# A graph network's layer ends: statistics moved between the last groups, zeroing moved to GpSimd, first dense products moved between the rows

## The diff under test

Four edits. The scaling and statistics of chunk `f` (`finish`) are placed after the group from which no edge can reach it any more: after groups 116, 117, ... 127 for chunks 0 to 11; the last chunk stays behind all groups. The zeroing of the sums moves to GpSimd for the second and third layer. In those layers up to 28 dense products of the first column chunk are placed ahead of the rows of chunks 4 to 10, four each. The identity products of a chunk's own rows move from after tile 0 to before tile 48.

```diff
+    final_after = [-(-(-(-(512 * (c + 1) + E - N) // P) - T1) // GRP) - 1 for c in range(NCH)]
...
             for l in range(3):
+                if l:
+                    for c, (c0, cw) in enumerate(CH):
+                        pool.wait_ge(rows_done, NCH * l + c + 1)
+                        G.memset(acc[:, c0:c0 + cw], 0.0).then_inc(acc_set, 1)
                 pool.wait_ge(tab_complete, l + 1)
...
+                def dense(k, n):
+
+                    c = DCH[k]
+                    o_, cw = bank[4 + (NCH * l + k) % 4], dcols(c)
+                    B = NBLK * l + (NT * k + n) // KB
+                    if n == 0 and NCH * l + k >= 4:
+                        pe.wait_ge(dense_added, NCH * l + k - 3)
+                    if n == 0 and k == 4:
+                        pe.wait_ge(aux_ready, l + 1)
+                    if n % KB == 0:
+                        pe.wait_ge(a_in[B % NBUF], 16 * (B // NBUF + 1))
+                    if n == NT - 1:
+                        for m in range(c * 4, min(NT, c * 4 + 4)):
+                            M.matmul(o_[:, (m - 4 * c) * P:(m - 4 * c + 1) * P], xr[:, m, :], ident[:, :],
+                                     start=False, stop=False)
+                    mm = M.matmul(o_[:, 0:cw], xr[:, n, :], abuf[B % NBUF][:, n % KB, 0:cw], start=n == 0, stop=n == NT - 1)
+                    if n % KB == KB - 1:
+                        mm.then_inc(a_used, 1)
+
+                done = 0
                 for c, (c0, cw) in enumerate(CH):
                     pe.wait_ge(ready, NCH * max(0, l - 1) + c + 1)
                     if c >= 4:
                         pe.wait_ge(hrow_ready, NCH * l + c - 3)
+                        for _ in range(4 if l and done < NBUF * KB else 0):
+                            dense(0, done)
+                            done += 1
                     for t in range(cw // P):
...
-                pe.wait_ge(hrow_ready, NCH * (l + 1))
                 q = 0
...
+                for k in range(NCH):
                     for n in range(NT):
...
+                        if k == 0 and n < done:
+                            continue
+                        if k == 0 and n % 4 == 0:
+                            pe.wait_ge(hrow_ready, NCH * l + n // 4 + 1)
+                        dense(k, n)
...
-                    V.memset(acc[:, c0:c0 + cw], 0.0).then_inc(acc_set, 1)
+                    if l == 0:
+                        V.memset(acc[:, c0:c0 + cw], 0.0).then_inc(acc_set, 1)
...
+                def finish(c):
+
+                    c0, cw = CH[c]
+                    dl.link(V.tensor_tensor(acc[:, c0:c0 + cw], acc[:, c0:c0 + cw], big[:, c0:c0 + cw], ALU.mult))
+                    dl.link(V.bn_stats(bst[:, c, :], acc[:, c0:min(c0 + cw, N)]))
...
+                    while f < NCH and final_after[f] <= q:
+                        assert a == T1 and DCH.index(f) < k
+                        dve.wait_ge(win_added, GT * l + (q + 1) * GRP)
+                        finish(f)
+                        f += 1
...
-                for c, (c0, cw) in enumerate(CH):
-                    dl.link(V.tensor_tensor(acc[:, c0:c0 + cw], acc[:, c0:c0 + cw], big[:, c0:c0 + cw], ALU.mult))
-                    dl.inc(V.bn_stats(bst[:, c, :], acc[:, c0:min(c0 + cw, N)]))
-                dl.wait()
+                for c in range(f, NCH):
+                    finish(c)
```

## The program it belongs to

```
norm = dinv[src] * ew * dinv[dst]
h    = x @ W                                    # "rows" of the layer
agg  = segment_sum(h[src] * norm[:, None], dst) # three layers in a row
x    = relu(batch_norm(agg + b))                # statistics over all 6250 nodes; no relu in the third layer
```

## Baseline

| what | value |
|---|---|
| median of 3 runs | 4404.68 us (4403.91 to 4405.47) |
| the profiled execution | 4402.57 us |
| its span | 4400.2 us |
| busy PE / DVE / POOL / ACT | 82% / 55% / 59% / 26% |
| dense products (L1003), busy | 1695.0 us in 3822 instructions |
| gathers of rows (L543), busy | 1453.0 us in 1536 instructions |
| 2800 to 2840 us (end of the first layer's dense part): busy PE, DVE, POOL | 40.00, 16.76, 29.24 us |
| 2880 to 2900 us: busy PE, DVE; granted TensorE clock | 3.81, 15.80 us; 0.50 |
| 2900 to 2920 us: the same | 17.02, 14.28 us; 0.96 |
| 3620 to 3640 us: the same | 13.44, 15.13 us; 0.70 |

### Profiler output for the unedited kernel

One profiled execution on the slowest core, in us unless ns is written; L12 is line 12 of the kernel. 1 busy time (PEld: TensorE's weight loads), 2 busy tenths in 40 slices (PEclk: granted clock), 3 DMA queues, 4 the chain that ended last, 5 costly groups with the idle time before them and its releaser, 6 DMA issues.

```text
span 4400.2 us, 57750 instructions
## 1 busy us (share of the span) xinstructions
PE 3591.3 (82%) x17006; PEld 2515.2 (57%) x17006; DVE 2413.3 (55%) x8286; ACT 1140.0 (26%) x2513; POOL 2612.3 (59%) x2737
## 2 busy tenths in 40 slices
PE   3677758888888777665499999979999969999993
PEld 3565557778777666662355555545555545555552
DVE  3334447777777656569245444445544454554446
ACT  1111147887778565542200000000000000000001
POOL 0000047666667777778577777737677755767772
PEclk8788878898888777878799999989999979999996
DMA  6787867777783333320387888758788858778871
GB/s 189 226 292 291 291 229 280 280 284 270 270 289 99 87 94 91 88 79 1 108 334 292 299 300 300 285 193 299 286 298 299 300 187 301 293 289 299 299 290 49
DMA packets 273376, 1026.64 MB, mean 233 GB/s; under 512 B 66086, under 2 KB 126021, under 8 KB 234160
## 3 DMA queue, kind: packets, MB, share of 16 engines
q1 hardware_dynamic: 157760, 714.07, 43.6%
q0 software_dynamic: 103792, 266.94, 18.4%
q10 hardware_dynamic: 11520, 41.95, 3.3%
HBM read 797.16 MB, written 225.58 MB: 232 GB/s over the span
## 4 chain that ended last, share of the span: by engine, by line
PE 62%; POOL 17%; DVE 9%; issue 7%; DMA 2%; SPq 2%; ACT 0%; POOLq 0%; DVEq 0%; ACTq 0%
PE bank L1003 36%; POOL arena L518 8%; PE bank L975 8%; POOL a_tab L498 7%; PE bank L843 3%; PE bank L858 3%; PE bank L861 3%; PE bank L792 2%; DVE arena L1052 2%; PE bank L803 2%; PE bank L789 2%; POOL stage L543 1%; PE bank L778 1%; PE bank L1008 1%; DVE arena L1150 1%
## 5 line engine op out<-in xcount | busy, mean ns | idle before, releaser
L543 POOL DMA_INDIRECT stage<-h_tab,earr x1536 | 1453.0, 946 | 715.8 <-issue 362.1
L1003 PE MATMUL bank<-arena,xr 128*128 128x512 f32 (+1 forms) x3822 | 1695.0, 590 | 44.5 <-DMA arena<-a_tab 38.6
L1003 PEld LDWEIGHTS bank<-arena,xr 128*128 128x128 f32 x3822 | 698.4, 191 | 758.7 <-issue 742.4
L518 POOL DMA_INDIRECT arena<-kv_tab,idxr x832 | 801.0, 963 | 351.6 <-issue 241.8
L1508 DVE TENSOR_TENSOR sums<-sums,bank 128x128 f32 x1536 | 432.9, 282 | 815.4 <-PE bank L975 809.2
L1479 DVE TENSOR_SCALAR oh<-iota_j,earr 128x128 f32<-128x128 f32 x1536 | 585.4, 384 | 87.7 <-DVE sums L1499 45.3
L698 ACT ACTIVATE rs<-mv,epsc 128x49 f32<-128x49 f32 (+1 forms) x6 | 1.9, 316 | 2114.5 <-DVE mv L1542 2012.8
L975 PEld LDWEIGHTS bank<-oh,stage 128*128 128x128 f32 x3072 | 409.0, 196 | 233.8 <-issue 187.8
L843 PE MATMUL bank<-xr,arena 128*128 x3328 | 435.2, 290 | 77.3 <-DVE arena L1204 50.3
L975 PE MATMUL bank<-oh,stage 128*128 128x128 f32 x3072 | 420.8, 282 | 51.1 <-DMA stage<-h_tab,earr 41.6
L843 PEld LDWEIGHTS bank<-xr,arena 128*128 128x128 f32 x3328 | 414.9, 205 | 82.2 <-issue 81.0
(11 more groups left out here) (216 smaller groups left out, 3065.2 us busy)
## 6 DMA issues: line engine op xcount, KB each, us to landing
arena<-a_tab SPq DMA_DIRECT2D x273, 1792.0 KB
a_tab<-stage SPq DMA_DIRECT2D x60, 1792.0 KB
a_tab<-sums POOLq DMA_DIRECT2D x31, 1792.0 KB, 11.9
kv_tab<-stage SPq DMA_DIRECT2D x48, 768.0 KB, 8.2
arena<-rel_d SPq DMA_DIRECT2D x52, 512.0 KB, 15.4
stage<-h_tab,earr POOLq DMA_INDIRECT x1536
arena<-key_d ACTq DMA_DIRECT2D x40, 512.0 KB, 5.0
arena<-in_edge_weight ACTq DMA_DIRECT2D x40, 512.0 KB, 8.4
```

The source lines that it names most:

```text
L518: G.indirect_dma_start(kv[b % 3][:, t, :], None, kv_tab, bass.IndirectOffsetOnAxis(idxr[:, b % 3, t:t + 1], 0))\
L543: G.indirect_dma_start(gring[:, (q % NG) * GRP + s, :], None, h_tab[l], bass.IndirectOffsetOnAxis(src_i[:, t:t + 1], 0)).then_inc(row_land ...
L1003: mm = M.matmul(o_[:, 0:cw], xr[:, n, :], abuf[B % NBUF][:, n % KB, 0:cw], start=n == 0, stop=n == NT - 1)
```

## A guess before measuring

TensorE was taken to pace each layer, with GpSimd's last gather and VectorE at its end and TensorE's rows with VectorE's scaling and zeroing at the next start; 4404.7 - 44 + 14.5 = 4375 us, range 4360 to 4391.

## Measured

The kernel needs nearly the same time, 0.47% less.

The change takes the kernel from 4403.91 us to 4383.97 us (medians of 5 runs each; 4402.04 to 4405.47 before, 4379.02 to 4385.03 after). The ratio is 0.9953 with a 95% interval of 0.9938 to 0.9967: faster by half a per cent. The time is 9 us above the forecast 4375 us and inside its range. The profiled execution has a span of 4376.8 us and is the fastest of its kernel, so the two traces differ by 23.4 us and the medians by 20.

What follows compares the result with a forecast made beforehand.

Steps and rivals of the forecast that it cites:

- The ends: At each of three layer ends, VectorE's scaling and statistics shrink from 16.5 us to about 1.9 us, saving 44 us together.
- The moved work fits between the last groups: Near each layer's end, eleven chunks at 1.3 us each fit into VectorE's free time, as GpSimd's gathers set the pace.
- The starts lose: At the starts of the second and third layers, a later last row loses 6.5 and about 8 us, 14.5 us together.
- the idle time: At the second layer's start, TensorE idles from 2931 to about 2942, against going on at 2935 before: 6.5 us lost.
- Late gathers are hidden: At layer starts GpSimd begins 18 us later, hidden because TensorE needs its first group 12 products after the fifth block.
- the zeroing by GpSimd: In the second and third layers, zeroing the sums lies in GpSimd's idle time; the sum has no term for it.

## Afterwards

### Why the prediction was right, and where it was off

The main cause is the move of VectorE's scaling and statistics off the end of each layer. The changed kernel has 2.1 us between its last window and the aggregation where it had 16.5, three times. With this move alone the kernel takes 4365.0 us (-39.4), with everything but this move 4426.8 us (+22.3), and the whole change 4384.0 us. The 28 dense products placed between the rows give more than half of the gain away again: without them the changed kernel takes 4355.7 us.

- **The ends: right.** The forecast was 44 us from 13 chunks shrinking to two. The traces show 43.1 us, and taking the move out of the whole change costs 42.8. The second figure isn't a second measure of the same thing: with the chunks back behind the last group the ends take 18.1 us and not 16.5, because the new code lets each piece wait for the one before it.
- **The moved work fits between the last groups: right, with a small cost.** The forecast put it at nothing. From a layer's first sums to its last window the changed kernel needs 0.1, 0.2 and 1.5 us more than before. VectorE had been busy 16.76 of 40 us before that end, from 2800 to 2840 us. It is nearly used up near the end, though: from 2842 to 2872 us it is busy 24.77 of 30 us in the changed kernel and was busy 16.24 before. The chain of waits runs through VectorE over the last groups, where it had run through GpSimd's gathers. With the moved statistics alone the chain there still runs through the gathers, so the two engines are close to even.
- **The starts lose: right in kind, too small in size.** The forecast was 6.5 and 8 us; the traces show 9.5 and 10.5 us. The mechanism is the forecast one: with 28 products between the rows the last row is ready 35 us after the first row product instead of 16.5, the saves follow it, and behind them comes the fifth matrix block, with 11.6 us without a product. Two terms were short. The first is the idle time: the forecast let TensorE end the first 28 products near 2935 us in the old kernel and go on near 2942 us in the new one, counted from the same start. Counted from the first row product these points are 38.2 us and 46.0 us, so the difference is 7.8 us and not 6.5 (8.4 us and not 8 in the third layer). The second is the clock behind the idle time, for which the sum had no term: the 12 products after the gap took 10.70 us, where 24 instructions at 0.376 us take 9.0 us, so 1.7 us more (2.0 us in the third layer, whose 12 products take 11.05 us). The granted clock was 0.61 in the stretch behind the gap and 1.00 from 2930 us on. The Trainium skill, page "TensorE: Matmul & The Clock Gate", section "What's actually happening", says that the clock is either half or full and that the gate follows how busy TensorE has been; the trace agrees with the fall to a mixture of 1.2 and 2.4 GHz after the gap. The trace of the kernel before already showed such a gap and its price, at the start of the first layer: TensorE waited 9.25 us for the fifth block, the granted clock from there to 2209 us was 0.54, and the 12 products took 12.05 us, 3.0 us more than at the upper clock:

```profile
2202.91 12.05 PE bank L1003 x24
2214.96 0.89 PE bank L975 x8
```

- **Late gathers are hidden: right for the whole change.** In the changed kernel the fourth gather was issued at 2922.94 us and its sums were due at 2936.95 us. The gathers cost nothing as long as the fifth block's products were still ahead of the first sums. With the fifth and sixth block loaded between the saves, the gathers showed up at once, with 5.7 us of idle time before the first sums, and the kernel took 4371.4 us.
- **What the sum did not name.** The forecast treated the zeroing by GpSimd as free and worth nothing by itself. Without the early products the kernel takes 4355.7 us: in that setting the zeroing by GpSimd, with the wait by chunk and the own part's place, brings 9.4 us over the moved statistics alone. About half of it is that the rows were paced by VectorE's scaling and zeroing (1.09 us a chunk) and are then paced by TensorE (98 instructions in 14.0 us). Most of the other half is the clock behind the rows: 1.00, where it was 0.73 with the moved statistics alone. The three weren't taken apart. The early products use up this gain and more: they cost 28.3 us in the medians and 23.4 us in the traces. The starts of the second and third layer alone give 27.8 us in the traces; 3.6 us of the difference lie at the start of the first layer, where the two kernels do the same work.

The account in medians is then: -39.4 (moved statistics), -9.4 (zeroing, chunk wait, own part), +28.3 (early products), together -20.5; the change by itself was measured at -20 against another set of runs of the kernel before.

In the traces the gain is 23.4 us and the forecast was 29.5. The starts lost 5.5 us more than forecast, the moved work cost 1.8 us where the sum had nothing, and the ends gave 0.9 us less. Against these 8.2 us stand 2.1 us that the trace after gained elsewhere, most of them at the start of the first layer, where both kernels do the same work: its 12 products behind the fifth block took 10.77 us instead of 12.05. That part is luck. The forecast's distance of 9 us in the medians is 3 us larger than these 6, mostly because the profiled execution is the fastest of its kernel, 5 us under the median.

### What to carry to other kernels

Work that closes a part of a result can move to the point from which nothing touches that part again; here the proof is by counting edges, and it gave 14.4 us at each of three layer ends. Before filling gaps with later work, look at what waits for the last of the earlier work: the products were ready to run, but the saves, the next loads and the gathers all hung on the last row, and delaying it by 18 us left TensorE idle for 11.6 us afterwards. And when one part of a change removes the gaps (the zeroing), another part meant to fill them may have nothing left to fill, so such parts are best timed singly.

### What the runs showed of the hardware that was not expected

- A gap of 11.6 us on TensorE cost 1.7 us more after its end: the granted clock was 0.69 in the gap and 0.61 in the 3.9 us behind it. The price varies: at the first layer's start, where all kernels run nearly the same code, a gap of 8.75 us was followed by 12 products in 10.77 us in the changed kernel and a gap of 9.25 us by 12.05 us in the kernel before, against 9.0 us at the upper clock. A gap of 5.7 us was followed by the lower clock too, with the fifth and sixth matrix block loaded between the saves: 0.54 in the 4 us behind it, and the eight instructions of a group's sums took 2.08 us instead of 0.89.
- Gathers that share the DMA engines with block loads land late. With those two blocks loaded between the saves, the last gather of the first group landed 6.25 us after its issue with a DMA share of 1.04; at the first layer's end in the kernel before, where few loads are left, it is 3.67 us. The Trainium skill, page "DMA: Bandwidth & Descriptors", section "Queues, rings and completion order", says that each DMA engine takes turns between the queues that have work; the later landing agrees with that, though no run here isolates it.
- Zeroing 128 x 512 floats took GpSimd 0.52 us and VectorE 0.48 us, so the move cost 0.04 us in the instruction's own length.
